# The first matmul of projection blocks 0 and 1 streams 2 to 16 columns more

**Trace summary.** The page is one execution under the profiler, slowest core; times in us unless marked ns, Lnnn a source line. Parts: engine busy times, 40 slices in busy tenths (PEclk is TensorE's granted clock), DMA queues, the critical chain, the costliest instruction groups (busy, mean ns, idle before and its releaser), DMA issues.

```text
span 962.1 us, 18762 instructions
## 1 busy us (share of the span) xinstructions
PE 948.7 (99%) x6589; PEld 947.2 (98%) x6589; DVE 766.3 (80%) x1689; ACT 523.6 (54%) x1089; POOL 391.9 (41%) x422
## 2 busy tenths in 40 slices
PE   8999999999999999999999999999999999999995
PEld 8999999999999999999999999999999999999995
DVE  5887887778977788767897688877888778986787
ACT  4555555546545455455554565554655555554554
POOL 2223464235632355323563245622555315552252
PEclk9999999999999999999999999999999999999998
DMA  8753245233451335513444224532255332462101
GB/s 181 187 116 72 61 105 133 50 72 72 105 131 41 73 72 109 133 51 55 95 101 118 66 40 105 137 73 66 39 107 144 80 60 51 99 157 64 40 18 49
DMA packets 305453, 84.85 MB, mean 88 GB/s; under 512 B 268240, under 2 KB 305360, under 8 KB 305360
## 3 DMA queue, kind: packets, MB, share of 16 engines
q1 hardware_dynamic: 304016, 82.87, 38.2%
q10 hardware_dynamic: 1344, 0.79, 0.3%
HBM read 58.46 MB, written 25.17 MB: 87 GB/s over the span
## 4 chain that ended last, share of the span: by engine, by line
PE 97%; SPq 1%; DVE 1%; issue 0%; DMA 0%; POOL 0%; POOLq 0%; ACT 0%; DVEq 0%
PE proj L432 41%; PE proj L443 21%; PE score L454 21%; PE ctx_ps L469 14%; SPq L300 1%; DMA adj_tiles<-in_adj 0%; SPq L322 0%; SPq L345 0%; DVE stats L801 0%; POOL out_inv L987 0%; DVE masked L764 0%; PE spare L406 0%; SPq L327 0%; DVE zy L812 0%; POOLq L84 0%
## 5 line engine op out<-in xcount | busy, mean ns | idle before, releaser
L568 ACT CAST g_hi<-proj 128x512 fp32r<-128x512 f32 x192 | 112.8, 588 | 162.9 <-PE proj L432 162.9
L992 POOL TENSOR_TENSOR hl_lo<-hl_full,hl_hi 128x384 fp32r<-128x384 f32 x126 | 151.0, 1211 | 95.4 <-ACT hl_hi L573 95.4
L432 PE MATMUL proj<-ht_hi,wr_hi 128*128 128x256 f32 x576 | 161.2, 281 | 0.0
L432 PE MATMUL proj<-ht_hi,wr_lo 128*128 128x256 f32 x576 | 161.0, 280 | 0.0
L432 PE MATMUL proj<-ht_lo,wl_hi 128*128 128x256 f32 x576 | 160.8, 280 | 0.0
L432 PE MATMUL proj<-ht_lo,wr_hi 128*128 128x256 f32 x576 | 160.7, 280 | 0.0
L432 PE MATMUL proj<-ht_hi,wl_hi 128*128 128x256 f32 x576 | 160.6, 279 | 0.0
L432 PE MATMUL proj<-ht_hi,wl_lo 128*128 128x256 f32 x576 | 160.6, 279 | 0.0
L749 DVE TENSOR_TENSOR g_lo<-proj,g_hi 128x512 fp32r<-128x512 f32 x192 | 129.7, 675 | 14.0 <-ACT g_hi L568 13.0
L443 PE MATMUL proj<-wt_hi,ht_hi 128*128 128x384 f32 x384 | 128.9, 336 | 1.0 <-DVE g_lo L749 1.0
L454 PE MATMUL score<-g_lo,ht_hi 128*128 128x384 f32 x384 | 129.3, 337 | 0.0
(11 more groups left out here) (107 smaller groups left out, 2324.7 us busy)
## 6 DMA issues: line engine op xcount, KB each, us to landing
x_res<-in_x SPq DMA_DIRECT2D x32, 384.0 KB, 4.0
z_rows<-zy SPq DMA_DIRECT2D x32, 384.0 KB, 2.4
tiles<-z_rows SPq DMA_DIRECT2D x128, 96.0 KB, 3.1
tiles<-in_x SPq DMA_DIRECT2D x124, 96.0 KB, 3.3
out<-zy SPq DMA_DIRECT2D x31, 384.0 KB, 2.7
adj_tiles<-in_adj SPq DMA_DIRECT2D x128, 64.0 KB, 2.8
adj_stage<-in_adj SPq DMA_DIRECT2D x32, 256.0 KB, 3.3
w_stage<-in_L_gnn_W_lin SPq DMA_DIRECT2D x2, 576.0 KB, 6.5
```

What stands on the lines that cost most here:

```text
L432: last = nc.tensor.matmul(proj[c][:, at:at + S], w[a][:, s.layer, k, c, :], ht[b][:, s.half, k, :], start=(step == 0), stop=(step == len(s ...
L568: nc.scalar.copy(g["hi"][:, c, :], proj[c][:, :]).then_inc(g_hi_ready, 1)
L992: nc.gpsimd.tensor_tensor(hl["lo"][:, i, 0:H], hl_full[:, i, :], hl["hi"][:, i, 0:H].bitcast(F32), ALU.subtract).then_inc(hl_lo_ready, 1)
```

**Timings so far.**

| | before |
|---|---|
| median of three runs | 963.68 us |
| the profiled execution | 963.81 us |
| its span | 962.1 us |
| mean granted TensorE clock | 0.997 |
| PE busy | 948.7 us (99%) |
| PEld (weight loads) busy | 947.2 us (98%) |
| DVE busy | 766.3 us (80%) |
| ACT busy | 523.6 us (54%) |
| POOL busy | 391.9 us (41%) |

**Task.**

```python
for l in range(L):                                   # L = 2
    m_left = jnp.einsum('bsh,oh->bso', h, W_left[l])
    m_right = jnp.einsum('bsh,oh->bso', h, W_right[l])
    u_left = jnp.einsum('bih,bjh->bij', h, m_left) / temper
    u_right = jnp.einsum('bih,bjh->bij', h, m_right) / temper
    u = u_left * adj_tri + u_left * diag_mask + u_right * jnp.swapaxes(adj_tri, 1, 2)
    delta_exp_u = jnp.exp(u) * adj
    attention = delta_exp_u / (jnp.sum(delta_exp_u, axis=2, keepdims=True) + 1e-10)
    h_lin = jnp.einsum('bsh,oh->bso', h, W_lin[l]) + b_lin[l]
    ctx = jnp.matmul(attention, h_lin)
    h = jax.nn.relu(_layer_norm(ctx, ln_a[l], ln_b[l]))
x = _layernorm(x + h)
```

**Patch.** The first of the nine matmuls on the W_right side streams `S + further` columns, in blocks 0 and 1, in every slot but the very first. The moving operand runs on from feature group k = 0 into the first columns of group k = 1 of the same buffer. Its results for the added columns go to columns 256 and on of the bank; the first W_left matmul later overwrites them.

```diff
+    FURTHER = (((2, 4), (8, 12)), ((6, 10), (14, 16)), ((0, 0), (0, 0)))
...
+            def turned(h, s):
+                return h[:, s.half].rearrange("p k s -> p (k s)")
+
+            def further(s, c):
+                return FURTHER[c][s.layer][s.half]
...
-                        last = nc.tensor.matmul(proj[c][:, at:at + S], w[a][:, s.layer, k, c, :],
-                                                ht[b][:, s.half, k, :],
+                        if step == 0 and side == 0 and not is_first(s):
+                            wide = S + further(s, c)
+                        else:
+                            wide = S
+                        last = nc.tensor.matmul(proj[c][:, at:at + wide], w[a][:, s.layer, k, c, :],
+                                                turned(ht[b], s)[:, k * S:k * S + wide],
                                                 start=(step == 0), stop=(step == len(steps) - 1))
```

**Forecast.** TensorE was taken to bound the kernel without waiting. From 963.7 us, a faster pace in blocks 0 and 1 takes 2.7 us and added columns cost 0.5 us: 961.5 us, range 956.0 to 965.0 us.

**Effect.** About level: a run takes 0.3% less time than it did.

The kernel takes 961.36 us (median of 9 runs, 960.85 to 962.91) where the kernel before, beside it, takes 964.6 us (9 runs, 963.29 to 965.67). The ratio is 0.997 with a 95% interval of 0.9961 to 0.998. The profiled execution took 961.21 us, with a span of 959.5 us (before 962.1).

The account below looks back on a forecast made before the run.

Parts of the forecast that it names:

- TensorE never waits in a way that matters: Whole span: TensorE bounds the kernel, its two longest waits 1.4 and 1.0 us, so each nanosecond between projection matmuls counts 63 times.
- the added columns cost 0.5 us: Widened first matmuls: 18 columns a slot, 1134 in all, at about 0.47 ns each, add 0.5 us or 0.05%.
- the certain part: What the change adds for certain: the streaming time of the added columns, 0.5 us.
- the pace depends on what went before: Blocks 0 and 1 follow 384-wide scores at 117.5 ns a matmul; block 2 follows context matmuls, partly 386 wide, at 113.9 ns.
- how weight loads and streams fall against each other: Claimed reason for 117.5 against 113.9 ns a matmul, as nothing waited; a wider first matmul changes that alignment.
- The other engines: Blocks 0 and 1: the other engines may set the pace, and then nothing is gained; no separate chance given.
- the block's weights or its bank: Blocks 0 and 1: weights or bank may set the pace, and then nothing is gained; no separate chance given.
- a third of an 8.2 us gain: Blocks 0 and 1 at block 2's pace would save 36 x 3.6 ns x 63 = 8.2 us; a third, 2.7 us, likeliest.
- the two clear cases: Whole kernel: 964.2 us if the pace does not change, about 956 us if all slots take block 2's pace.
- the strongest way to the slower side: Block 2 or the context also falls to the slow pace: 4.1 us, 968.3 us with the columns; slower by over 0.2%: 0.10.

**Why the prediction was right, and where it was off.**

The forecast was 961.5 us, a little faster; measured were 961.36 us, against 964.6 us before. As a gain, 2.2 us had been forecast; the medians differ by 3.2 us and the spans of the two profiled executions by 2.6 us. The main cause is this: a stream of 256-column matmuls with a weight load each shows two steady paces on TensorE, 117.7 and 113.3 ns from start to start, and keeps the one it is in for as long as the width stays the same. Blocks 0 and 1, 36 such matmuls in each slot, ran at the slow one throughout. A first matmul that is 2, 4 or 8 columns wider tips block 0 into the fast one within four to six matmuls, which takes it from 2117 to 2062, 2075 and 2061 ns, in 47 of 63 slots: 2.31 us of the 2.42 us that the trace shows over those slots.

That TensorE never waits in a way that matters, so that each nanosecond between matmuls counts: right for 48 of the 63 slots. It missed the first and the last of each group of eight slots (phases 0 and 7), where the context already waited for the softmax of the slot before. In those of phase 0 blocks 0 and 1 became some 0.13 us faster before that wait, and the slot only 0.03 us. In those of phase 7 the change tipped nothing, but with 2 columns in their block 0 (the widths in reverse order) they took 14.67 to 14.75 us where they had taken 14.69 to 14.73: no clear gain there. The list of waits did not show this; the timeline does, in that VectorE's last softmax product starts 0.81 and 0.80 us ahead of the context's first weight load, before and after the change.

That the added columns cost 0.5 us: the right size (they are 1144 over the 63 slots and not 1134, as the first slot drops out). Where the pace did not tip, block 0 with 12 columns took 4 ns more and block 1 with 16 columns 7 ns more, 0.3 to 0.4 ns a column, where 0.47 had been read from the matmuls of 384 columns; so the certain part is 0.4 to 0.5 us.

That the pace depends on what went before, and a wider first matmul may change it: right, and shown. That the reason is how weight loads and streams fall against each other is not shown. With the same widths dealt out to the slots in reverse order, block 0 took the same 2121, 2061, 2075 and 2062 ns, each with its width. With another matmul first in block 0 it again took 2062, 2075, 2062 and 2121 ns, and 2117 ns in that order without added columns. The other engines are not the cause either: with the reverse order, block 0's times followed the widths and not the slots. A pace that comes with the block's weights or its bank falls too: with block 1 left at its old width, it took 2040 ns where block 0 ended fast (more only in slots whose last distance holds a wait for the softmax), and 2120 ns where it did not.

That a third of an 8.2 us gain would come, 2.7 us: this number was a guess between the two clear cases, and that it came out near is luck: it held none of the reasons that follow. The full gain, both blocks fast in every slot, would have been a little larger, 135 ns a slot (4237 to 2062 + 2040 ns) or 8.5 us, since the 113.9 ns read from block 2 has a few slow matmuls in it. Of it, the 16 slots of layer 1, half 1 gave nothing, as 12 columns do not tip block 0 (2.2 us; half of these are slots of phase 7, where 2 columns brought no clear gain either). In 32 slots the 10 and 14 columns of block 1 threw back to the slow pace what block 0 had made fast (79 and 86 ns each, 2.6 us, before any wait). In phase 0 about 0.1 us in each of 7 slots went into the wait (0.7 us). The rest, some 0.5 us, is the added columns, the later tipping with 4 columns (13 ns in each of 16 slots) and 2 to 3 ns more in a context without a wait.

That the strongest way to the slower side was columns pushing matmuls out of step: this happened, but inside the gain and not on top of the time before, and in block 1, not in block 2 or the context. It is the largest loss within the change: with block 1 left alone the kernel took 958.72 us, a ratio of 0.9947 (0.993 to 0.9964) to the one before.

What stays open is what in TensorE or its memory makes the two paces. In the trace a weight load starts 110 ns ahead of its matmul at the fast pace and 114 to 115 ns ahead at the slow one, while the load after it starts within about 4 ns of the matmul's start at both. So the extra time lies between a load's start and its matmul. Why is not shown. Nor is it shown what about the wider matmul tips the pace: its columns also delay the matmul behind it by 0.3 to 0.4 ns each and are written beyond column 255 of the bank, and no run takes these apart. The Trainium skill, page "TensorE: Matmul & The Clock Gate", section "Back-to-back issue gap", says that the spacing of matmuls in a stream with weight loads is set by both operations together. The trace agrees in so far as load and matmul shift together. The page's table for isolated matmuls has 262 cycles for 256 columns; in the stream with weight loads here the runs show 272 and 282, and these count.

**What to carry to other kernels.**

When a tuned stream of equal matmuls has stretches with different distances between starts and no wait, look for two steady paces, and try a few columns more on one matmul: here 2 columns, some 1 ns, saved 55 ns in their block and, with the next block left as it was, 80 ns in that one. Measure it width by width and place by place, since 8 columns tipped the stream behind the scores and did not within it. Once it is fast, leave it alone, and look next for a wait just behind it that takes the gain.

**What the runs showed of the hardware that was not expected.**

- Two steady paces for the same matmul at the same granted clock, 113.3 and 117.7 ns for 256 columns; a stream stayed at the slow one over 36 matmuls and at the fast one over 32.
- Which one it takes depends on the width of one matmul at its head, and not in one direction: behind 384-column matmuls 2, 4 and 8 columns tip it and 12 do not; within a slow stream of 256 columns 2, 4 and 12 do and 8 do not; in a fast stream 6 leave it fast, and 10 and 14 make it slow.
- A wait in front of the context goes with it too: block 2 behind such a context lasted 2056 ns in most slots and 2120 ns in some, and 2056 ns behind every context without a wait. In the kernel before, 4 of 63 slots had the slow one; with block 0 alone widened, 8. So a gain ahead of a wait can cost 64 ns behind it; what picks the pace there is not shown.
